# Two graph layers with an LSTM between: attention weights built with the sending node on the partitions, score rows spread by transfers, a bias applied as a maximum

**Profiler page.** How to read it: one execution, slowest core, us unless ns; L and a number is a source line. 1 busy time by engine, 2 the same in 40 slices (tenths; PEclk the granted TensorE clock), 3 DMA queues, 4 the chain that set the end, 5 groups by cost and what they waited for, 6 DMA issues and landing times.

```text
span 794.5 us, 14137 instructions
## 1 busy us (share of the span) xinstructions
PE 755.1 (95%) x4948; PEld 677.5 (85%) x4948; DVE 645.0 (81%) x1884; ACT 619.5 (78%) x1406; POOL 59.6 (7%) x49
## 2 busy tenths in 40 slices
PE   2799999999999999999999999999999999999886
PEld 2588888899898989889898998989898898988875
DVE  4668886889779897889878897798978898787876
ACT  2757779697978889597986979788895979869656
POOL 1100110010100101001100101001010011000010
PEclk9999999999999999999999999999999999999989
DMA  7100000100040000400022000400004000110011
GB/s 230 42 7 1 28 1 24 57 1 28 2 132 2 8 21 1 133 1 28 1 62 73 0 28 1 133 1 4 25 1 133 1 27 2 50 32 1 5 49 54
DMA packets 52580, 28.43 MB, mean 36 GB/s; under 512 B 1440, under 2 KB 51616, under 8 KB 52512
## 3 DMA queue, kind: packets, MB, share of 16 engines
q1 hardware_dynamic: 52512, 27.55, 11.7%
HBM read 19.15 MB, written 8.39 MB: 35 GB/s over the span
## 4 chain that ended last, share of the span: by engine, by line
PE 71%; DVE 13%; ACT 9%; DMA 3%; issue 2%; SPq 1%; DVEq 0%
PE ps_b L462 5%; PE ps_a L462 5%; PE ps_b L474 5%; PE ps_a L474 5%; PE ps_b L463 5%; PE ps_a L463 5%; PE ps_b L410 3%; PE ps_a L486 3%; PE ps_b L486 3%; PE ps_a L487 3%; PE ps_a L494 3%; ACT gates_a L569 3%; PE ps_b L487 3%; PE ps_b L494 3%; DMA x_norm_b<-in_x 2%; PE ps_a L410 2%
## 5 line engine op out<-in xcount | busy, mean ns | idle before, releaser
L569 ACT ACTIVATE gates_b<-ps_b,bias 128x256 f32<-128x256 f32 (+2 forms) x312 | 158.9, 566 | 46.1 <-PE ps_b L494 39.5
L569 ACT ACTIVATE gates_a<-ps_a,bias 128x256 f32<-128x256 f32 (+2 forms) x312 | 158.0, 568 | 33.3 <-PE ps_a L494 27.4
L462 PE MATMUL ps_a<-h_hi_a,W_x_hi 128*128 128x256 f32 (+2 forms) x312 | 104.1, 346 | 4.5 <-DVE h_hi_a L689 3.5
L462 PE MATMUL ps_b<-h_hi_b,W_x_hi 128*128 128x256 f32 (+2 forms) x312 | 104.0, 346 | 4.3 <-DVE h_hi_b L689 3.1
L463 PE MATMUL ps_b<-h_hi_b,W_x_lo 128*128 128x256 f32 (+2 forms) x312 | 99.0, 330 | 0.0
L463 PE MATMUL ps_a<-h_hi_a,W_x_lo 128*128 128x256 f32 (+2 forms) x312 | 98.5, 328 | 0.0
L474 PE MATMUL ps_b<-h_lo_b,W_x_hi 128*128 128x256 f32 (+2 forms) x312 | 74.3, 334 | 0.4
L474 PE MATMUL ps_a<-h_lo_a,W_x_hi 128*128 128x256 f32 (+2 forms) x312 | 73.5, 331 | 0.0
L462 PEld LDWEIGHTS ps_b<-h_hi_b,W_x_hi 128*128 128x128 f32 x312 | 59.4, 190 | 10.6 <-issue 4.8
L462 PEld LDWEIGHTS ps_a<-h_hi_a,W_x_hi 128*128 128x128 f32 x312 | 58.9, 189 | 10.0 <-issue 3.8
L486 PE MATMUL ps_b<-t_hi_b,W_h_hi 128*128 128x256 f32 (+2 forms) x192 | 62.9, 334 | 3.0 <-DVE t_hi_b L689 3.0
(11 more groups left out here) (170 smaller groups left out, 1850.6 us busy)
## 6 DMA issues: line engine op xcount, KB each, us to landing
x_norm_b<-in_x SPq DMA_DIRECT2D x8, 512.0 KB, 6.1
x_norm_a<-in_x SPq DMA_DIRECT2D x8, 512.0 KB, 7.2
x_res_b<-in_x SPq DMA_DIRECT2D x8, 512.0 KB, 4.6
x_res_a<-in_x SPq DMA_DIRECT2D x8, 512.0 KB, 5.0
out_x<-xo_b SPq DMA_DIRECT2D x8, 512.0 KB, 3.2
out_x<-xo_a SPq DMA_DIRECT2D x8, 512.0 KB, 3.2
hn_a<-in_WihT SPq DMA_DIRECT2D x2, 256.0 KB, 3.7
hT_a<-in_WhhT SPq DMA_DIRECT2D x1, 256.0 KB, 4.6
```

The source lines that it names most:

```text
L462: mm(ps, W_x_hi[:, c:c + P], x_hi, start=True, stop=False)
L569: nc.scalar.activation(S.gate[scratch(k)][:, gate, 0:w], S.ps[block.bank][:, 0:w], ACT.Tanh, bias=bias[:, c:c + 1], scale=1.0 if gate == G ...
```

**Old kernel.**

| | before |
|---|---|
| median time of three runs | 797.37 us |
| the profiled execution: time, span | 796.98 us, 794.5 us |
| granted TensorE clock, mean | 0.992 |
| PE busy | 755.1 us, 95% |
| DVE busy | 645.0 us, 81% |
| ACT busy | 619.5 us, 78% |
| POOL busy | 59.6 us, 7% |
| chain that ended last | PE 71%, DVE 13%, ACT 9%, DMA 3% |
| DMA | 28.43 MB, mean 36 GB/s |

**Computes.**

```python
# 128 batches of x, each 128 nodes x 128 features, float32; adj is 128 x 128
h = relu(layernorm(x))
h = relu(einsum('ts,bsh->bth', adj, h @ Wg0 + bg0))         # bias inside: adds (row sum of adj) * bg0
h = relu(einsum('ts,bsh->bth', adj, h @ Wg1 + bg1))
for p in 1..4:                                              # LSTM over windows of p nodes; the last
    h[:, last node of each window] = lstm_last(Wih[p-1], Whh[p-1], windows of p nodes)
x = x + h
h = relu(layernorm(x))
Wh = h @ W;  s1 = Wh @ a1;  s2 = Wh @ a2                    # a = (a1, a2)
e = leaky(s1[:, :, None] + s2[:, None, :])                  # leaky(v) = max(0.2 v, v)
e = where(adj == 0, -inf, e)
x = x + softmax(e, axis=-1) @ Wh
```

**Patch.**

1. The first graph layer's bias, an outer product of a row sum and bg0, was a second multiplication into the bank of H, followed by a Relu on ScalarE. Now VectorE takes the maximum of the product and the negated bias, and what this leaves out (relu(v+b) = max(v,-b)+b) is folded into the second layer's bias.
2. In rounds 0 to 6 of each stream (14 of 16 groups) the scores are built with the sending node on the partitions. The columns s1 and s2 are written to device memory and read back as rows on all partitions; GpSimd adds the mask to both; VectorE takes each receiver's maximum from the row of s2 (leaky is monotone), which is spread as a row in the same way, and subtracts it; the exponential is one instruction for four batches. S and PT are left out there; the last round keeps them.
3. The layer norms are worked in halves, with their small operations on GpSimd. Constants come in fewer transfers, the first load in two halves, and the last store in three. The order of the work is a new fixed one (START, LOOP, END).

```diff
             elif kind == "H":
-                mm(ps, Wg0_sb[:, :], half(S.U, k), start=True, stop=False)
-                mm(ps, b0_rows[:, :], r_rows[:, :], start=False, stop=True).then_inc(S.filled[part], 1)
+                mm(S.ps[b.bank][:, :], Wg0_sb, half(S.U, k), start=True, stop=True).then_inc(S.filled, 1)
...
             elif kind == "out":
+                weights = S.prob if spreads(g) else S.PT      # spreads(g): g < ROUNDS - 1
...
+            elif kind == "H":     # VectorE
+                nc.vector.tensor_tensor(by_batch(half(S.h1, k), BB), by_batch(S.ps[b.bank][:, :], BB),
+                                        neg_B[:, :].unsqueeze(1).to_broadcast([P, BB, P]), ALU.max)\
...
             elif kind == "exp":
+                if spreads(g):
+                    act.wait_ge(S.lowered, g * 2 + k + 1)
+                    nc.scalar.activation(half(S.prob, k), half(S.prob, k), ACT.Exp).then_inc(S.exp_ready, 1)
+                    return
...
             elif kind == "add":
+                if spreads(g):
+                    dve.wait_ge(S.masked, g * 2 + k + 1)
+                    nc.vector.tensor_tensor(s, s, second, ALU.add).then_inc(S.scored, 1)
...
             elif kind == "top":
+                if spreads(g):
+                    dve.wait_ge(S.others_masked, g * 2 + k + 1)
+                    nc.vector.tensor_reduce(S.most[:, c], by_batch(s, BB), AX.X, ALU.max).then_inc(S.most_ready, 1)
+                    dve.wait_ge(S.most_ready, g * 2 + k + 1)
+                    nc.vector.tensor_tensor(S.most[:, c], S.most[:, c], S.WhX[:, c, S1], ALU.add)\
+                        .then_inc(S.sum_ready, 1)
+                    dve.wait_ge(S.sum_ready, g * 2 + k + 1)
+                    nc.vector.scalar_tensor_tensor(S.top[:, c], S.most[:, c], ALPHA, S.most[:, c], ALU.mult, ALU.max)\
+                        .then_inc(S.top_ready, 1)
...
+            elif kind == "sub":
+                s = half(S.prob, k)
+                dve.wait_ge(S.tops_in, (g + 1) * 16)
+                dve.wait_ge(S.leaky_ready, g * 2 + k + 1)
+                nc.vector.tensor_tensor(s, s, half(S.others, k), ALU.subtract).then_inc(S.lowered, 1)
...
         def pool_norm(pool, N, g, piece):
+            if piece in (6, 7):
...
+                nc.gpsimd.tensor_scalar(N.neg_mean[:, c], N.mv[:, c, 0], -1.0, None, ALU.mult)
+                nc.gpsimd.tensor_scalar(N.var[:, c], N.mv[:, c, 1], EPS, None, ALU.add).then_inc(N.var_ready, 1)
...
+                nc.gpsimd.tensor_tensor(N.rstd[:, c], N.var[:, c], neg_half[:, c], ALU.pow).then_inc(N.rstd_ready, 1)
...
+                nc.gpsimd.tensor_tensor(N.shift[:, c], N.neg_mean[:, c], N.rstd[:, c], ALU.mult)\
+                    .then_inc(N.shift_ready, 1)
...
+            elif kind == "mask":
+                came, rows, row_mask, signalled = ((S.others_in, S.others, mask, S.others_masked) if k < 2 else
+                                                   (S.rows_in, S.prob, maskT, S.masked))
+                pool.wait_ge(came, (g + 1) * 16)
+                s = by_batch(half(rows, k % 2), BB)
+                nc.gpsimd.tensor_tensor(s, s, row_mask[:, :].unsqueeze(1).to_broadcast([P, BB, P]), ALU.add)\
+                    .then_inc(signalled, 1)
...
+        def spread_rows(sp, S, g):
+            to, there = score_rows[S.s], S.rows_out
+            wait_emptied(sp, S, S.block["W.2", 2, g])
+            for n in (S1, S2):
+                sp.dma_start(to[n].rearrange("b t -> t b"), S.WhX[:, :, n], allow_slow_non_contiguous=True)\
+                    .then_inc(there, 16)
+            sp.wait_ge(there, (g + 1) * 32)
+            sp.dma_start(S.others[:, :], to[S2].rearrange("b t -> (b t)").unsqueeze(0).to_broadcast([P, COLS]))\
+                .then_inc(S.others_in, 16)
+            sp.dma_start(S.prob[:, :], to[S1].rearrange("b t -> (b t)").unsqueeze(0).to_broadcast([P, COLS]))\
+                .then_inc(S.rows_in, 16)
+        def spread_tops(sp, S, g):
+            to, there = score_rows[S.s, 2], S.tops_out
+            sp.wait_ge(S.top_ready, 2 * g + 2)
+            sp.dma_start(to.rearrange("b t -> t b"), S.top[:, :], allow_slow_non_contiguous=True).then_inc(there, 16)
+            sp.wait_ge(there, (g + 1) * 16)
+            sp.dma_start(S.others[:, :], to.rearrange("b t -> (b t)").unsqueeze(0).to_broadcast([P, COLS]))\
+                .then_inc(S.tops_in, 16)
```

More of the change, by code:

```diff
@@ L85, in split, with placed, merge @@
     return kind, int(number) if number else 0
[L88 to L101, removed]
+def placed(word, base):
+    at = max(word.find("+"), word.find("-"))
+    return (word, base) if at < 0 else (word[:at], base + int(word[at:]))
+def merge(turns, table, base):
+    words = {name: iter(table[name]) for name in "AB"}
+    return [(name, *placed(next(words[name]), base)) for name in turns]
+PROGRAM = merge(START_TURNS, START, 0)
+for period in range(1, ROUNDS - 1):
+    PROGRAM += merge(LOOP_TURNS, LOOP, period)
+PROGRAM += merge(END_TURNS, END, ROUNDS - 1)
 def gates_in(item):
@@ L125, in plan_blocks @@
         elif kind in ("g", "q", "o") and STEPS[number][1] == 0:
-            name, made = f"g.{number}", [(m, item) for m in gates_in(item)]
+            made = [(f"g.{number}", m, item, item) for m in gates_in(item)]
         else:
[L128 to L135, removed]
@@ L154, in merge @@
[L154 to L172, removed]
@@ L173 @@
[L173 to L188, removed]
+            made = []
+        for block_name, j, filled_in, emptied_in in made:
+            plan.append(Block(block_name, j, g, EMPTIER.get(kind, "act"), filled_in, emptied_in, len(plan)))
@@ L189, in build @@
+    for n, b in enumerate(sorted(plan, key=lambda b: (at[b.filled_in, b.group], b.j))):
+        b.filling = n + 1
+    for engine in ("act", "dve"):
+        mine = [b for b in plan if b.engine == engine]
+        for n, b in enumerate(sorted(mine, key=lambda b: (at[b.emptied_in, b.group], b.j))):
+            b.emptying = n + 1
+    return plan
+PLANS = {name: plan_blocks(name) for name in "AB"}
+def build(nc, x, early, bg1, late, lstm, out, score_rows):
     ctx = ExitStack()
@@ L238, in build @@
             S.plan = PLANS["AB"[s]]
-            S.blocks = {item: [b for b in S.plan if b.item == item] for item in {b.item for b in S.plan}}
+            S.block = {(b.name, b.j, b.group): b for b in S.plan}
+            S.lead = {}
+            for name, item, g in PROGRAM:
+                if name == "AB"[s] and split(item)[0] in ("g", "q", "o"):
+                    S.lead.setdefault((split(item)[1], g), item)
             S.x_res = sb("x_res_" + c, [P, COLS])
@@ L259, in build @@
             S.top = sb("top_" + c, [P, GB])
+            S.others = S.hT
+            S.most = sb("most_" + c, [P, GB])
             S.rsum = sb("rsum_" + c, [P, GB])
@@ L398, in pe_item, with wait_filled, wait_emptied, later @@
-        def pe_item(pe, S, r, item, parts):
+        def wait_filled(eng, S, block):
+            eng.wait_ge(S.filled, block.filling)
+        def wait_emptied(eng, S, block):
+            eng.wait_ge(S.emptied[block.engine], block.emptying)
+        def later(*blocks):
+            return max(blocks, key=lambda b: b.emptying)
+        def take(pe, S, block):
+            if block.nth >= NBANK:
+                wait_emptied(pe, S, S.plan[block.nth - NBANK])
+        def leads_step(S, item, g):
+            return S.lead[split(item)[1], g] == item
@@ L399, in pe_item @@
+        def pe_item(pe, S, g, item):
             mm = nc.tensor.matmul
             kind, k = split(item)
-            mine = S.blocks.get(item)
-            part = part_of(item)
-            q = r - 1 if part == ATT else r
-            def by_four(block, lhs, rhs):
-                take(pe, S, r, parts, block)
-                for b in range(BB):
-                    c = (block.j * BB + b) * P
-                    last = mm(S.ps[block.bank][:, b * P:(b + 1) * P], lhs[:, c:c + P], rhs[:, :],
-                              start=(b == 0), stop=True, skip_group_check=True)
-                last.then_inc(S.filled[part], 1)
@@ L414, in transposed, with block @@
[L414 to L429 removed]
+            def block(name, j=None):
+                return S.block[name, split(name)[1] if j is None else j, g]
@@ new lines, in by_four, with transposed @@
+            def by_four(b, lhs, rhs):
+                take(pe, S, b)
+                for n in range(BB):
+                    c = (k * BB + n) * P
+                    last = mm(S.ps[b.bank][:, n * P:(n + 1) * P], lhs[:, c:c + P], rhs,
+                              start=(n == 0), stop=True, skip_group_check=True)
+                last.then_inc(S.filled, 1)
+            def transposed(b, src):
+                take(pe, S, b)
+                for n in range(BB):
+                    c = (k * BB + n) * P
+                    last = nc.tensor.transpose(S.ps[b.bank][:, n * P:(n + 1) * P], src[:, c:c + P], ident[:, :])
+                last.then_inc(S.filled, 1)
@@ new lines, in pe_item @@
```

(225 more changed lines are left out.)

647 lines of the change are left out of this document (298 added, 349 removed).

**Predicted.** TensorE, busy 199.15 of 200 us between 200 and 400 us, was taken as the bound. Savings of 39.4 us, less 5 given back, plus 4 at the start, made 38.4 us less: 759 us, range 744 to 776.

**Outcome.** The kernel now needs 5.8% more time.

The changed kernel takes 845.11 us (median of four runs, 840.94 to 846.45) against 797.57 us. The ratio on record is 1.0583 with a 95% interval of 1.0543 to 1.0623: slower by 5.8%, where 759 us was forecast. First the page of the kernel after: span, busy time by engine, and two of the 40-slice lines.

The account below looks back on a forecast made before the run.

Parts of the forecast that it names:

- The transfers have most of a period to finish, so they cost nothing: Score rows sent through device memory in the loop: they have most of a period to finish, so charged nothing.
- Time taken from TensorE shortens the end nearly one for one: Middle of the kernel: TensorE is the bound, so 39.4 us taken from it comes back until another engine takes over.
- The prices: TensorE's removed work: S 18.2 us and PT 11.3 us over 14 groups, 32 bias multiplications 9.9 us; together 39.4 us.
- VectorE takes 41 us more; give back 5: VectorE gains 32 maxima and 28 subtractions, about 41 us, rising from 84% to some 93% busy; TensorE's waits cost 5 us.
- The mask additions on GpSimd cost nothing: GpSimd's mask additions to the score rows have most of a period to finish, so charged nothing.
- The start: First 20 us, TensorE busy only 5.49: half loads, fewer constants and shorter preparation start it some 4 us sooner.
- The rival that was named: VectorE's 41 us more, GpSimd's additions and late score rows hold TensorE back some 45 us beyond the saving: 805 us; slower 0.06.

**Why the prediction was wrong.**

The main cause: in every round of the loop VectorE, which works in order, reaches the maxima of the score rows before those have come back from device memory, and TensorE runs dry behind it. VectorE waited 72.7 us there and TensorE 69.3 us. With the rows written as 8 pieces of 512 bytes in place of 1,024 single elements, and all else kept, the kernel took 778.5 us, where the changed kernel took 845.1 us (866.9 us in a second measurement, with longer writes), and both waits were gone. By the first figure the late rows make some 67 of the 86 us between forecast and result; the other 19 are open.

**"The transfers have most of a period to finish, so they cost nothing": the step that failed first.** The fixed order gives them no such time: the chain of column writes (10.8 us), row back (4.3 us) and mask (1.3 us) is longer than the work that VectorE has in front of the first maximum, by 4 to 7 us, twice a round. The forecast took a consumer's place from the period and not from the list of items. That the place counts was shown on one chip: there the changed kernel took 866.9 us, and with the maxima alone standing 4 to 6 us later in the order 825.4 us, VectorE's wait falling from 87.7 to 21.2 us. The write's length counts as well: there it was 11.3 to 12.1 us (between 200 and 620 us), in the first measurement 9.8 to 10.8 us, and the same kernel took 22 us more. The Trainium skill, "DMA: Bandwidth & Descriptors", Specifications, says that pieces under 512 bytes run below line rate, with a read-modify-write; the trace agrees that they are slow (9.3 us for one column of 1,024 elements, 1.6 us for two writes of 8 rows of 512 bytes), but gives no sight of the mechanism.

**"Time taken from TensorE shortens the end nearly one for one": failed too.** The prices (1.30 + 0.81 us a group, 0.31 us for each bias multiplication) make 5.5 us a round of both streams. With the writes made cheap, a round still took 91.4 us against 92.9: 1.5 us less. The bias part alone, put into the kernel before, took 804.9 us against 798.4, slower by 0.8%, though 32 multiplications were left out. Each had taken at most 0.23 us by the starts around it, not 0.31; but emptying H had moved from ScalarE to VectorE, TensorE waited 13 times for that, and between 200 and 600 us it was idle 5.9 us where it had been idle 1.7. So TensorE's 199.15 of 200 us did not mean that work taken from it and put on VectorE comes back as time. That the turn of the three engines through each LSTM step sets the round is likely, and not shown.

**"VectorE takes 41 us more; give back 5":** its busy time rose by 48 us, to 692.9 us. The 41 us, less the layer norm's small operations (15 us in the kernel before), would be 26; the two small operations on the maxima, which the sum left out, add another 26. VectorE was not the bound in the changed kernel, busy 168.4 of 200 us in the loop as before (169.0); with cheap writes it is busy 191.5. The 5 us given back were too few, as the bias part alone shows: a saving of at most 7 us (an estimate from 32 at 0.23 us) turned into a loss of 6.5 us. Yet with cheap writes, giving the 32 maxima of H back to ScalarE changed nothing (777.5 against 778.5 us), so what holds the cheap kernel at 778 us rather than 759 us is not settled.

**"The mask additions on GpSimd cost nothing": not so in the trace, its price open.** With cheap writes 45 of VectorE's instructions, each beside an instruction of GpSimd, are longer than others of their line and shape, by 32 us over the run; t_lo of stream B takes 1.46 us beside a mask addition and 0.51 us without, and TensorE waits 0.91 us for it. This is a candidate for the open 19 us; no run tested it.

**The start: right, and undersized.** TensorE is busy 29.1 us of the first 40 us against 21.3 us, 7.8 us more where 4 were forecast.

**The rival that was named** put the slowdown on VectorE's load, GpSimd's additions and late rows together, 805 us. Late rows alone were the larger part, the result is 40 us above that figure, and slower had been given a chance of 0.06. The clock, 0.50 for some microseconds after a gap, is mainly a consequence: with useless multiplications put into the gaps its mean was 0.986 (0.950 in the changed kernel) and the kernel still took 858.9 us, 8 us less than the changed kernel's 866.9 us with writes as long.

**What to carry to other kernels.**

A transfer is off the critical path only if its consumer's place in its engine's fixed order comes later than the landing; count the work in front of the consumer, and price a strided write by its number of pieces. An engine that is 99% busy in a trace need not give back what is taken from it: records overlap, one can grow when its neighbour goes, and the work that moves elsewhere can hold the engine up. Before trusting a saving, make one small part of the change alone and see whether the round gets shorter.

**What the runs showed of the hardware.**

One write of 1,024 single 4-byte elements took 9.3 to 9.7 us in eight of 14 rounds, up to 13 us in the others, and two issued together 10 to 12.7 us, so they overlap. Writing one after the other, to have the first sooner, took 929.5 us over the run, 84 us more than the changed kernel in its first measurement and 63 us more than in its second. The length of two together differed by over a microsecond between these two measurements of the same kernel.

In the changed kernel VectorE's operation on 128x4 maxima with two inputs took 1.18 us at 387.12 us, while GpSimd added masks, and 0.16 us at 394.57 us, when it did not. The Trainium skill, "SBUF — State Buffer", Who interferes with whom, says that a VectorE instruction with two SBUF inputs contends with a GpSimd instruction that reads SBUF; these two rows agree with it. With cheap writes the cast t_hi of stream A, with one input, took 1.29 us beside a mask addition too, and 0.34 us without one in the changed kernel.
